# Two stacked recurrent layers: layer 1's state becomes TensorE's stationary operand, in four column tiles

**Profiler page.** How to read it: one execution, slowest core, us unless ns; L and a number is a source line. 1 busy time by engine, 2 the same in 40 slices (tenths; PEclk the granted TensorE clock), 3 DMA queues, 4 the chain that set the end, 5 groups by cost and what they waited for, 6 DMA issues and landing times.

```text
span 3558.0 us, 332694 instructions
## 1 busy us (share of the span) xinstructions
PE 3537.4 (99%) x139842; PEld 3535.4 (99%) x139842; DVE 2475.2 (70%) x16488; ACT 2757.2 (77%) x20578; POOL 701.1 (20%) x2957
## 2 busy tenths in 40 slices
PE   7999999999999999999999999999999999999999
PEld 7999999999999999999999999999999999999999
DVE  6667776777666767776777667666776667767776
ACT  6777777777777777777777777777777777777777
POOL 2121112111211121112211121112111211121111
PEclk8999999999999999999999999999999999999999
DMA  3000000000000000000000000000000000000000
GB/s 143 0 0 0 0 0 0 0 0 0 24 0 0 0 0 0 0 0 0 0 24 0 0 0 0 0 0 0 0 0 24 0 0 0 0 12 0 6 3 3
DMA packets 3963, 21.11 MB, mean 6 GB/s; under 512 B 473, under 2 KB 1009, under 8 KB 3313
## 3 DMA queue, kind: packets, MB, share of 16 engines
q1 hardware_dynamic: 3952, 20.99, 1.5%
HBM read 12.60 MB, written 8.39 MB: 6 GB/s over the span
## 4 chain that ended last, share of the span: by engine, by line
PE 99%; DVE 0%; DMA 0%; ACT 0%; issue 0%; SPq 0%; POOLq 0%
PE banks L462 92%; PE banks L445 7%; DMA w_f_x<-wx 0%; DVE w_part_h L373 0%; DVE z_sum L403 0%; DVE w_part_x L373 0%; DVE h_wide L409 0%; ACT h_wide L328 0%; DVE b_tmp L361 0%; DVE b_rest L366 0%; ACT h_banks L330 0%; DVE b_part L364 0%; ACT w_part_x L300 0%; SPq L168 0%; POOLq L53 0%
## 5 line engine op out<-in xcount | busy, mean ns | idle before, releaser
L462 PE MATMUL banks<-h_wide,w_part_h 128*128 128x32 f16 x131584 | 3313.5, 176 | 8.6 <-DVE h_wide L409 7.1
L462 PEld LDWEIGHTS banks<-h_wide,w_part_h 128*128 128x128 f16 x131584 | 3301.9, 96 | 10.4 <-DVE h_wide L409 8.7
L328 ACT ACTIVATE h_wide<-z_sum 128x4 f16<-128x4 f32 x8224 | 1694.2, 206 | 785.9 <-DVE z_sum L403 269.7
L403 DVE TENSOR_REDUCE z_sum<-banks 128x4 f32<-128x24 f32 x8224 | 1503.4, 183 | 922.1 <-PE banks L462 260.5
L409 DVE TENSOR_TENSOR h_wide<-h_banks,h_wide 128x4 f16<-128x4 f32 x8224 | 1297.7, 158 | 153.8 <-ACT h_banks L330 1.3
L330 ACT ACTIVATE h_banks<-z_sum 128x4 f32<-128x4 f32 x8224 | 1300.6, 158 | 0.0
L316 ACT ACTIVATE h_chunk<-z_sum 128x8 f32<-128x8 f32 x4112 | 798.6, 194 | 7.6
L229 POOL TENSOR_TENSOR x_part<-x_next,h_chunk 128x32 f16<-128x32 f32 x512 | 129.3, 252 | 2638.4 <-ACT h_chunk L316 2638.4
L445 PE MATMUL banks<-x_part,w_part_x 128*128 128x64 f16 x8256 | 264.1, 193 | 0.4 <-DVE z_sum L403 0.4
L445 PEld LDWEIGHTS banks<-x_part,w_part_x 128*128 128x128 f16 x8256 | 251.2, 98 | 0.5 <-issue 0.4
L242 POOL TENSOR_TENSOR X<-X,h_chunk 128x32 f32 (+1 forms) x512 | 128.5, 251 | 79.1 <-ACT h_chunk L316 25.9
(11 more groups left out here) (19 smaller groups left out, 15.4 us busy)
## 6 DMA issues: line engine op xcount, KB each, us to landing
X<-x_t SPq DMA_DIRECT2D x1, 8064.0 KB, 27.5
out_t<-X SPq DMA_DIRECT2D x3, 2048.0 KB, 7.6
w_f_x<-wx SPq DMA_DIRECT2D x4, 512.0 KB, 4.7
w_f_h<-wh SPq DMA_DIRECT2D x4, 512.0 KB, 6.3
out_t<-X SPq DMA_DIRECT2D x1, 1024.0 KB, 4.4
out_t<-X SPq DMA_DIRECT2D x1, 512.0 KB, 2.8
out_t<-X SPq DMA_DIRECT2D x1, 256.0 KB, 2.0
X<-x_t SPq DMA_DIRECT2D x1, 128.0 KB, 4.1
```

Source lines behind the costliest of these rows:

```text
L328: nc.scalar.activation(h_part[l][(u + 1) % 2][:, half(h), HI, :], z[:, half(h), :], ACT.Tanh, scale=1.0 / WSCALE)
L403: nc.vector.tensor_reduce(z_sum[l][u % 2][:, half(h), :], z_terms(l, h, u), AX.XY, ALU.add).then_inc(sum_ready[l][h], 1)
L462: last = nc.tensor.matmul(banks[:, at:at + NW], w_part["h", l][:, k, w, m * P:(m + 1) * P], h_wide[l][odd][:, k, :], start=(hk, m % MH, k, ...
```

**Timings so far.**

| what | before |
|---|---|
| time, median of 3 | 3559.58 us (3559.43 to 3560.03) |
| profiled execution, its own time | 3559.78 us |
| its span | 3558.0 us |
| TensorE busy | 3537.4 us (99%) |
| VectorE busy | 2475.2 us (70%) |
| ScalarE busy | 2757.2 us (77%) |
| GpSimd busy | 701.1 us (20%) |
| granted TensorE clock, mean | 0.997 |
| share of TensorE in the chain that ended last | 99% |

**Computes.**

```python
def rnn(x, h0, Wx, Wh, b):                  # x: 2 x 2048 x 512, fp32
    xw = jnp.einsum('ntd,dh->nth', x, Wx) + b
    def step(prev_h, xw_t):
        next_h = jnp.tanh(prev_h @ Wh + xw_t)
        return (next_h, next_h)
    _, hs = jax.lax.scan(step, h0, jnp.swapaxes(xw, 0, 1))
    return jnp.swapaxes(hs, 0, 1)

x = x + rnn(x, cond_1024, L0_Wx, L0_Wh, L0_b)
x = x + rnn(x, cond_1024, L1_Wx, L1_Wh, L1_b)
```

**Modification.** In layer 1 the two operands change places. The state (128 x 32 for each input block) is the stationary operand and Wh moves, 128 columns at a time. The outputs of four such matmuls stand in four groups of 32 columns of the array and of 32 partitions of PSUM; 4 input blocks x 2 weight parts x 4 groups are again 32 matmuls. The product then has the state's rows on partitions, and VectorE transposes it in blocks of 32x32 into the other product bank, where the reduction reads it. Layer 1 goes whole: one reduction, two tanh, one remainder of twice the length, where there were two of each. Layer 0 is as it was. On VectorE layer 1's remainder stands between the two reductions of layer 0, as its second half did before.

```diff
         def z_terms(l, h, u):
 
 
-            first, second = sorted((z_bank(l, h), xw_at(l, h * MH) + u * TERMS * B))
-            return bass.AP(banks, first, [[(H + 1) * len(L) * BANK, P], [GROUP, MH], [1, B],
+            first, second = sorted((z_bank(l, h), xw_at(l, 0 if l else h * MH) + u * TERMS * B))
+            return bass.AP(banks, first, [[(H + 1) * len(L) * BANK, P], [GROUP, M if l else MH], [1, B],
                                          [second - first, 2], [B, TERMS]])
 
+
+
+        z_rows = banks[:, z_bank(1, 0):z_bank(1, 0) + P]
+        z_turned = banks[:, z_bank(1, WHOLE):z_bank(1, WHOLE) + M * GROUP].rearrange(
+            "p (m g) -> p m g", m=M)[:, :, 0:NW]
+
+        def moved(k, w):
+
+            return w_part["h", 1][:, k, w, :].rearrange("p (m q c) -> p q m c", q=Q, m=M)
...
+            def step1(turn, u):
+                z = z_sum[1][u % 2]
+                act.wait_ge(sum_ready[1][WHOLE], steps_done(turn, u))
+                nc.scalar.activation(h_part[1][(u + 1) % 2][:, :, HI, :], z[:, :, :], ACT.Tanh, scale=1.0 / WSCALE)
+                nc.scalar.activation(h_out(1, WHOLE), z[:, :, :], ACT.Tanh,
+                                     scale=1.0 / WSCALE).then_inc(tanh_done[1][WHOLE], 1)
+                store(1, turn, u)
...
-                    step(0, c, u)
-                    step(1, c, u)
+                    step0(c, u)
+                    step1(c, u)
...
+            def turn1(now):
+                dve.wait_ge(z_ready[1][WHOLE], now)
+                nc.vector.transpose(z_turned, z_rows).then_inc(z_turned_ready, 1)
+
+            def total1(u, now):
+                dve.wait_ge(z_turned_ready, now)
+                nc.vector.tensor_reduce(z_sum[1][u % 2][:, :, :], z_terms(1, WHOLE, u), AX.XY,
+                                        ALU.add).then_inc(sum_ready[1][WHOLE], 1)
+
+            def remainder1(u, made):
+                dve.wait_ge(tanh_done[1][WHOLE], made)
+                part = h_part[1][(u + 1) % 2]
+                nc.vector.tensor_tensor(part[:, :, LO, :], h_out(1, WHOLE), part[:, :, HI, :],
+                                        ALU.subtract).then_inc(h_ready[1][WHOLE], 1)
 
             for u in range(U):
                 for h in range(H):
-                    total(0, h, u, steps_done(0, u))
+                    total(h, u, steps_done(0, u))
                 for h in range(H):
-                    remainder(0, h, u, steps_done(0, u))
+                    remainder(h, u, steps_done(0, u))
                 split_layer1(u)
 
             with dve.Fori(1, C + 1) as c:
                 due = count(c, 0)
                 for u in range(U):
                     now = due
-                    total(0, 0, u, now)
-                    remainder(1, 1, (u - 1) % U, now)
-                    total(0, 1, u, now)
-                    remainder(0, 0, u, now)
-                    total(1, 0, u, now)
-                    remainder(0, 1, u, now)
-                    total(1, 1, u, now)
+                    total(0, u, now)
+                    remainder1((u - 1) % U, now)
+                    total(1, u, now)
+                    for h in range(H):
+                        remainder(h, u, now)
+                    turn1(now)
                     if u + 1 < U:
                         due = count(c, u + 1)
-                    remainder(1, 0, u, now)
+                    total1(u, now)
 
...
+            def step1(odd):
+                pe.wait_ge(h_ready[1][WHOLE], due)
+                for k in range(M):
+                    for w in range(S):
+                        for q in range(Q):
+                            last = nc.tensor.matmul(
+                                z_rows[q * NW:(q + 1) * NW, :], h_wide[1][odd][:, k, :],
+                                moved(k, w)[:, q, :, :], start=(k, w) == (0, 0),
+                                stop=(k, w) == (M - 1, S - 1), skip_group_check=True, tile_position=(0, q * NW))
+                last.then_inc(z_ready[1][WHOLE], 1)
...
-                        step(0, v % 2)
-                        step(1, v % 2)
+                        step0(v % 2)
+                        step1(v % 2)
```

More of the change, by code:

```diff
@@ L30, in residual_rnn_pair @@
     NW = 32
+    Q = P // NW
     H = 2
+    WHOLE = H - 1
     V = 8
@@ L87, in h_out @@
         def h_out(l, h):
-            at = h * BANK + l * MH * B
-            return h_banks[:, at:at + MH * B].rearrange("p (m b) -> p m b", m=MH)
+            count = M if l else MH
+            at = h * BANK + l * M * B
+            return h_banks[:, at:at + count * B].rearrange("p (m b) -> p m b", m=count)
         def z_bank(l, h):
@@ L137, in residual_rnn_pair @@
         h_ready = [[sem(f"h_ready_{l}_{h}") for h in range(H)] for l in L]
+        z_turned_ready = sem("z_turned_ready")
         h_used = [[sem(f"h_used_{l}_{part}") for part in range(len(PARTS))] for l in L]
@@ L148, in steps_done, with states_before @@
             return turn * U + (u + 1)
-        def states_before(l, h):
-            return 1 if (l, h) == (1, 1) else 0
+        def states_before(l):
+            return l
         def chunks_done(c):
@@ L261, in _ @@
                     pool.sem_inc(h_used[l][part], used(l, -1, part))
[L262 to L266, removed]
+            pool.sem_inc(z_ready[1][WHOLE], U)
+            pool.sem_inc(z_turned_ready, U)
+            pool.sem_inc(sum_ready[1][WHOLE], U)
+            pool.sem_inc(h_ready[1][WHOLE], U)
             pool.sem_inc(h_stored[1], U)
@@ L276, in _ @@
                 nc.gpsimd.tensor_copy(h_part[l][0][:, :, HI, :], start).then_inc(h0_hi, 1)
[L277 to L283, removed]
+            pool.wait_ge(h0_hi, 1)
+            for h in range(H):
+                nc.gpsimd.tensor_tensor(h_part[0][0][:, half(h), LO, :], start[:, half(h), :],
+                                        h_part[0][0][:, half(h), HI, :], ALU.subtract).then_inc(h_ready[0][h], 1)
             turn(0, layer1=False)
@@ L308, in _ @@
             act.wait_ge(h0_hi, len(L))
-            nc.scalar.activation(h_out(1, 1), cond[:, :].rearrange("p (m b) -> p m b", m=M)[:, half(1), :],
-                                 ACT.Copy).then_inc(tanh_done[1][1], U + 1)
+            nc.scalar.activation(h_out(1, WHOLE), cond[:, :].rearrange("p (m b) -> p m b", m=M),
+                                 ACT.Copy).then_inc(tanh_done[1][WHOLE], U + 1)
             def store(l, turn, u):
@@ L317, in store, with step0 @@
                                      scale=1.0 / WSCALE).then_inc(h_stored[l], 1)
-            def step(l, turn, u):
+            def step0(turn, u):
                 store_first = u == U - 1
-                z = z_sum[l][u % 2]
+                z = z_sum[0][u % 2]
                 for h in range(H):
-                    act.wait_ge(sum_ready[l][h], steps_done(turn, u))
+                    act.wait_ge(sum_ready[0][h], steps_done(turn, u))
                     if h == H - 1 and store_first:
-                        store(l, turn, u)
-                    nc.scalar.activation(h_part[l][(u + 1) % 2][:, half(h), HI, :], z[:, half(h), :], ACT.Tanh,
+                        store(0, turn, u)
+                    nc.scalar.activation(h_part[0][(u + 1) % 2][:, half(h), HI, :], z[:, half(h), :], ACT.Tanh,
                                          scale=1.0 / WSCALE)
-                    nc.scalar.activation(h_out(l, h), z[:, half(h), :], ACT.Tanh,
-                                         scale=1.0 / WSCALE).then_inc(tanh_done[l][h], 1)
+                    nc.scalar.activation(h_out(0, h), z[:, half(h), :], ACT.Tanh,
+                                         scale=1.0 / WSCALE).then_inc(tanh_done[0][h], 1)
                 if not store_first:
-                    store(l, turn, u)
+                    store(0, turn, u)
+            def step1(turn, u):
[5 more added lines that the diff above has]
+                store(1, turn, u)
             for u in range(U):
-                step(0, 0, u)
+                step0(0, u)
                 if u < len(W_BLOCKS):
@@ L399, in count, with total, remainder @@
                 return dve.snap(registers[u % 2])
[L401 to L410, removed]
+            def total(h, u, now):
+                dve.wait_ge(z_ready[0][h], now)
+                nc.vector.tensor_reduce(z_sum[0][u % 2][:, half(h), :], z_terms(0, h, u), AX.XY,
+                                        ALU.add).then_inc(sum_ready[0][h], 1)
+            def remainder(h, u, made):
+                dve.wait_ge(tanh_done[0][h], made)
+                part = h_part[0][(u + 1) % 2]
+                nc.vector.tensor_tensor(part[:, half(h), LO, :], h_out(0, h),
+                                        part[:, half(h), HI, :], ALU.subtract).then_inc(h_ready[0][h], 1)
+            def turn1(now):
[10 more added lines that the diff above has]
+                                        ALU.subtract).then_inc(h_ready[1][WHOLE], 1)
             for u in range(U):
                 for h in range(H):
```

(24 more changed lines are left out.)

**Effect.** Change in run time: +11.8%.

The changed kernel takes 3981.19 us (median of 4 runs, 3980.63 to 3981.47), the kernel before 3559.81 us on the same chip: a ratio of 1.118, 95% interval 1.117 to 1.120. The profiled execution has a span of 3979.6 us at a mean granted clock of 1.00.

A forecast was written before the change was run, and what follows sets the result against it. TensorE's pace was to give way to layer 1's loop: 15 x 1.83 + 3.7 = 31.2 us a turn, 128 turns and 37 us of beginning, about 4030 us. Predicted 4050 us, range 3800 to 4800, slower 0.95.

The forecast's parts named there:

- strongest way to no loss: Whole kernel: turning over and waits cost little, loop 1.6 us, turn 27.5 us, 3555 us; faster 0.04, within 0.2% 0.01.
- The loop, forecast at 1.83 us: Layer 1's state, per step: 0.48 matmuls + 1.00 tail + 0.30 turning over + 0.05 longer operands = 1.83 us.
- Matmuls and the time to the first reader: Layer 1's loop: 0.48 us of matmuls, then last matmul to reduction as in layer 0 alone, 33.77 to 34.03.
- The transposition: Layer 1's loop: turning over 128 columns, 0.30 us, from a 128x128 cast of 0.22 us and four columns' 0.16 us.
- The rest, from the reduction back to TensorE: Layer 1's tail after its reduction begins: reduction, tanh, store, remainder, with 0.05 us for operands twice as long; 0.79 us.
- the four tiles run side by side: Layer 1's matmuls: a round of four tiles lasts as long as one 128-column matmul, 55 to 64 ns.
- The turn's border: Once a turn: projections 2.05, layer 0's 0.81, layer 1's 0.48 and 0.3 us for VectorE's order; about 3.7 us.
- The projections: At the turn's border: both projections stand in layer 1's loop once a turn, 2.05 us.
- The wait from layer 0's first matmul to layer 1's: At the turn's border: layer 0's matmuls 0.81 us, plus 0.3 us for layer 1's remainder behind layer 0's first reduction.
- Layer 1's own matmuls: 32 matmuls of 128 moving columns in eight rounds of four tiles: 0.48 us.
- The risk of a lower clock: Whole kernel: idle gaps may drop the granted clock to 0.50 (1.2 GHz), giving about 5000 us; no separate chance given.
- the 4700 us for tiles that run partly in turn: Layer 1's tiles run partly one after another, matmuls 0.81 us, some 4700 us in all; no separate chance given.

**Why the prediction was right, and where its terms were off.**

**The main cause.** The change trades TensorE's throughput, which set the pace, for the latency of one layer's loop. Layer 1 went whole: its 32 matmuls can't begin before the whole state is there, and its reduction can't begin before the last of them, so nothing of its tail (reduction, tanh, remainder) runs beside its own matmuls. A pair of steps of both layers took 1.60 us before, all of it matmuls, and takes 1.82 us after, all of it layer 1's loop; 0.22 us in each of the 15 x 128 pairs within the 128 turns (a turn is 16 steps of both layers and their projections) is the slowdown of 421 us. A kernel with layer 1 whole, but the operands as before and no transposition, took 4002.4 us against 3559.8 us, which is more than the whole slowdown of the change (3981.2 us). With layer 1's remainder put ahead of layer 0's first reduction on VectorE as well it took 3900.1 us: its pair was 1.78 us against 1.62 us for all matmuls, and that gap is the exposed tail. The swap of the operands then changes little: the product is out 0.32 us sooner (0.68 us from the first matmul to the transposition, against 1.00 us to the reduction) and the transposition takes 0.37 us. The loop is 1.82 us.

**The transposition decides whether the exchange pays.** With the transposition left out of the changed kernel, whose layer 1 then isn't the reference's, the time was 3513.5 us, below the kernel before (3559.8 us). So with column tiles the loss needs both, the whole state, which costs the overlap, and the transposition, which spends what the column tiles win; with the operands as before the whole state loses by itself. The forecast named as its strongest way to no loss a loop of 1.6 us with a turn of 27.5 us; without the transposition the loop was 1.58 us and the turn 27.1 us.

**The loop, forecast at 1.83 us, was 1.82 us.** The path was the one forecast, layer 1's matmuls, transposition, reduction, tanh and remainder, with layer 0's work inside. That the sum came out within 0.01 us is luck in part, as its terms were off both ways. Matmuls and the time to the first reader were put at 0.48 + 0.26 = 0.74 us and took 0.68 us. The 0.26 us was read where layer 0 ran alone, with its matmuls priced at 25.2 ns; there they start 27 ns apart, so twenty take 0.55 us and not 0.50, and about 0.05 us of matmuls was counted as tail. The transposition was put at 0.30 us and took 0.37 us (0.33 us and the wait behind it); its estimate came from a cast of 128x128 between other memories, and it was the term of the loop most mis-sized. The rest, from the reduction back to TensorE, was put at 0.79 us with its longer operands and took 0.77 us.

**That the four tiles run side by side was assumed, and held.** Four matmuls in a row, one in each group of 32 columns of the array, make a round, and the forecast let a round take no longer than one matmul. No row before had such a matmul. In the trace the four starts of a round lie within 10 ns, and most rounds follow one another by 56 ns. The projections' matmuls of 64 columns start 29 ns apart (1.88 us / 64), so I estimate 59 ns for one of 128 columns by itself: a round of four takes no longer. The Trainium skill states the same in "TensorEngine Tiling (Array Packing)", section Key Properties: tiles operate independently and can load and multiply in parallel. The trace agrees.

**The turn's border, forecast at 3.7 us, was 3.4 us.** Once a turn both projections stand in layer 1's loop. From layer 1's last step of a turn (1821.71) to its next (1825.15) there are 3.44 us. The projections take 1.88 us of it, not 2.05: I divided the group's busy time by its count, which takes in the end of the last matmul of each group, where the trace has 64 matmuls between 1822.27 and 1824.15. The wait from layer 0's first matmul to layer 1's was 1.00 us, not 1.1. Layer 1's own matmuls held TensorE for 0.56 us, not 0.48. The terms added up to 3.64 us and were rounded up to 3.7. That makes 128 x 0.26 = 33 us of the 49 us between the sum's 4030 us and the measured time; the pair, a little under 0.01 us too long 15 x 128 times, makes about 15 us more. The 4050 us of the forecast stands 20 us above its own sum, without a reason given.

**The risk of a lower clock didn't come true.** The forecast named idle gaps as a way to a granted clock of 0.50. In the changed kernel TensorE idles 0.29 us of 1.82, at a mean clock of 1.00. With the transposition doubled, in a single run, TensorE idled 0.66 us of 2.18, the clock fell to 0.50 in parts, and the kernel took 5319.1 us where the sum at full clock is about 4680 us. The range of 3800 to 4800 us took in the 4700 us for tiles that run partly in turn, but not the forecast's own 5000 us for the lower clock; neither happened.

**What the forecast didn't separate** is going whole from swapping the operands. It summed one loop for both, and so had the time without saying that the first, with the operands as before, costs all of it.

**What to carry to other kernels.**

When an engine at 99% sets the pace of a recurrence, first write down the loop of each state as a sum of latencies and compare it with the engine's time per step: here 1.60 us of work for both layers hid a loop by halves (1.50 us where layer 0 ran alone), and could not hide one that goes whole (1.78 us; 1.82 us with column tiles and the transposition). Work taken off the busy engine pays only down to that loop, so an operation put on the loop (a transposition of 0.37 us) must be shorter than what the same change takes off the same loop (0.32 us), whatever the engines' busy shares say. In-order engines add a loop of their own: a remainder written behind the other layer's reduction held two of the kernels here at 1.82 and 1.58 us a pair: layer 1 whole with the operands as before, and the changed kernel without the transposition.

**What the runs showed of the hardware that I had not expected.**

- Going from column tiles to the full array has a price, about 0.10 us here. The last of the 32 column-tiled matmuls starts at 1801.67 + 0.63 - 0.22 = 1802.08, and layer 0's first at 1802.23. That is 0.15 us, against 0.056 us from one round of four to the next; with the operands as before, layer 0's first matmul follows layer 1's last by 25 ns. The Trainium skill ("TensorEngine Tiling (Array Packing)", Key Properties) says that changing the tiling mode drains the engine; the gap agrees with that. No run separates it from the load of layer 0's first weights, which starts at 1802.23 too. On the way back no price shows: TensorE idles 0.29 us for the state, and layer 1's first matmul starts 0.05 us after the remainder has ended, as with the operands as before (0.06 us).
- With one more transposition in the loop, the same program (one run) swings between a clock of 1.00 and 0.50 within its turns. Column-tiled matmuls feel it (0.63 us to 1.04 us for a group of 32), full-width ones of 32 columns hardly (0.97 to 1.03 us).
- The granted clock in the records isn't always what the matmuls show. In turn 0, where layer 0 runs alone, it is 0.50 in the trace of before and 1.00 in that of after, and yet matmuls of 32 columns last 188 ns in both, against 176 ns later at 1.00.
